# Attention with gathered keys on eight cores: the rotary swap as one fp32 matmul inside the pair step, and other orders of the copies

## The chip, the cores and the metric

The kernel runs on one Trainium2 chip, on all 8 of its cores; each core computes one of 8 batch entries with the same program. The metric is the device time of the slowest core, in microseconds (us). It was 232.93 us in the median of three runs.

## The reference, cut to what matters

One block of cross attention and one linear layer, in fp32. Queries come from 224 rows of x, keys and values from 750 rows of a context. Each query sees at most nine keys: those from seg - 8 to seg.

```python
q_c  = layernorm(x) @ W_dq                       # 224 x 384
kv_c = ctx @ W_kvc                               # 750 x 256
q_nope = q_c @ W_uq   (16 heads x 128)
q_rope = rope(q_c @ W_qr)   (16 heads x 64),  k_rope = rope(kv_c @ W_kr)
scores = (q_nope . (kv_c @ W_uk) + q_rope . k_rope) * scale, masked to the window
out = softmax(scores) @ (kv_c @ W_uv) @ W_o
x = x + out
x = x + layernorm(x) @ binarized(weight).T + bias
```

rope() of a head turns its two halves x1, x2 into x1*cos - x2*sin and x1*sin + x2*cos. The second product of each needs the halves swapped.

## The kernel before

Each engine has its own program, and the engines meet through semaphores. Five stages follow each other. First the 750 context rows are compressed and written as a key table to memory, with their rope part. Second x is normalised and projected to q_c. Third comes the **pair stage**, fourth the **score stage**, and last the value projection, W_o, the second norm and the linear layer.

The precision scheme matters for the counts. A value is split in a high part (rounded by a copy to the type fp32r) and a low part (the rest, by a subtraction), and a product is then three fp32r matmuls, as `three` at line 961 does. Where an operand is left in fp32, one matmul instruction is issued, which the trace shows as two records (line 1090: 72 matmuls, 144 records).

**Pair stage** (loops of p over 8 pairs of heads, and one closing round). TensorE (line 1121) does for pair p: `query(p, 2)`, the rope projection W_qr (3 fp32 matmuls); `query(p, 0)` and `query(p, 1)`, the nope projections of the two heads (3 each); `absorb(p-1)`, the product with W_uk of the pair before (12 fp32r matmuls); and `swap(p)`, which swaps the halves with a permutation matrix PERM, as two fp32r matmuls on the high and the low part of the rope projection (RSP).
ScalarE (line 498) does for p: the high part of the rope projection (line 504); `rotated_high(p-1)`, two copies of the rotated queries (lines 495, 496); the high part of the weight block uk (`split`, line 418), which waits for that block's load; the high part of the nope projection NOPE(p) (515); and the two high parts of the absorbed queries QL(p-1) (522).
VectorE (line 801) does for p: the low part of the rope projection (805), its product with cos (808), `rotated_low(p-1)` (784), the low part of NOPE(p) (815), the low parts of QL(p-1) (822), then `rotate(p)` (790 and twice 797: product with sin, and the sum), and one slice of the mask (718).
The SP queue loads the weights in one written order (qr, uq, uq, uk for each pair) into 8 slots. A block's load is issued when the block eight places before it is used up (`unit`, line 303), so that uk(p) is issued when `absorb(p-2)` has ended. GpSimd takes the low part of uk after ScalarE's high part (line 352), and issues two gathers of key rows for each pair (line 375).

**Score stage** (n over 8 blocks of two tiles). TensorE (line 1188): `keys_t(2n+1)` turns a gathered tile, `turn(n-1)` turns the scores, `score(2n)` (6 products of nope queries, then one of rope and one of the mask), `probs_t(n-2)` turns the probabilities, `keys_t(2n+2)`, `score(2n+1)`, and two `weighted`, the sums over the values (12 matmuls). ScalarE (line 564): `keys_high(2n+1)` (490), `exp(n-1)` (531), `probs_high(n-2)` (552), `keys_high(2n+2)`, `scores_copy(n)` (541), two `sums_high` (557). VectorE (line 870): `softmax_max(n-1)` (841, 843), `keys_low(2n+1)` (779), `softmax_norm(n-1)` (851, 853, 855), `probs_low(n-2)` (862), `keys_low(2n+2)`, two `sums_low` (868). `keys_t(t)` waits for `keys_low(t-1)`, and `weighted` for `probs_low`.

Of the kernel before, what the change touches and what calls it, by code (L numbers as in the profile page):

```python
# [32 lines left out]
GPT = 2  # L33
# [14 lines left out]
BT = 2  # L48
# [93 lines left out]
def program(nc, x, ctx, seg, segg, kvc, kr, dq, uq, uk, qr, uv, wo, ff, ffn, bias, cst, pre, hot, out):  # L142
# [5 lines left out]
    with es:  # L148
        def sb(name, shape, dt=f32):
            return es.enter_context(nc.sbuf_tensor(name, shape, dt))  # L150
# [6 lines left out]
        def sem(name):  # L157
# [51 lines left out]
        QCF = R4F[:, 0:QC_N].rearrange("p (k n) -> p k n", k=KC)  # L209
        o = QC_N  # L210
        NOPE = R4[:, o:o + NOPE_N].rearrange("p (b s n) -> p b s n", b=2, s=2)
        RSP = R4[:, o + NOPE_N:o + NOPE_N + RSP_N].rearrange("p (b s n) -> p b s n", b=2, s=2)
        ROPE = GF[:, 0:NR * HI].rearrange("p (b n) -> p b n", b=NR)
        ROW = GR_[:, NR * HI:NR * TW].rearrange("p (b n) -> p b n", b=NR)
        assert NR * TW <= 2 * KD * N
# [13 lines left out]
        WRAW = sb("w_raw", [128, NW, UW])  # L229
        WHI = sb("w_high", [128, NW, UW], f32r)  # L230
        C = sb("consts", [128, CW])
        PERM = sb("perm", [128, 128], f32r)
        IDENT_R = sb("ident_r", [128, 128], f32r)
        ONE_R = sb("one_r", [128, 2], f32r)
        KL = sb("rope_low_mask", [128, NT, 128], f32r)
# [28 lines left out]
            "tab_mm row_full row_hi row_lo row_t_mm row_t rope_mm row_rt row_rope mean_mm mean_hi mean_lo mean_clear "  # L264
            "w_hi_act w_hi_dve w_hi_pool w_lo_pool w_lo_dve w_sign w_used "
            "x_sum x_chain ln_mean_mm ln_sub ln_sq ln_sqpart ln_sqsum ln_var_mm ln_std ln_ve ln_inv ln_n1 ln_n2 ln_rstd y_hi y_lo y_lo_pool "
            "qc_f nope_hi nope_lo rp_hi rp_lo swap_mm rope_t1 rope_t2 rope_sum qr_hi qr_b qr_lo abs_mm ql_hi ql_lo "
            "kt_mm kt_hi kt_lo s_mm s_copy turn_mm sm_max sm_sub sm_exp sm_sum sm_rec sm_norm pt_mm pt_hi pt_lo pv_mm cs_hi cs_lo "
            "uv_mm att_hi att_lo x_half x_add x_bias alpha_abs alpha_ready ff_sign ff_mm ff_scale ff_add_pool ff_add_dve").split()
        S = {n: sem(n) for n in names}  # L270
# [137 lines left out]
        def _(act):  # L408
# [89 lines left out]
            for p in range(PAIRS + 1):  # L498
                if p < PAIRS:
                    b = 4 * (p % 2)  # L500
                    act.wait_ge(S["w_used"], at("qr", p) + 1)
                    if p >= 2:
                        act.wait_ge(S["swap_mm"], p - 1)
                    act.activation(RSP[:, p % 2, 0, :], psn(b + 1, 0), ACT.Copy).then_inc(S["rp_hi"], 1)
                else:
                    keys_high(0)
                q = p - 1
                if 0 < p < PAIRS:
                    rotated_high(q)
                if p < PAIRS:  # L510
                    split(min(at("qr", p) + NW, at("uk", PAIRS - 1)))
                    act.wait_ge(S["w_used"], at("uq", 2 * p + 1) + 1)
                    if p >= 2:
                        act.wait_ge(S["w_used"], at("uk", p - 2) + 1)
                    act.activation(NOPE[:, p % 2, 0, :], PS[:, b, 0:2 * N], ACT.Copy).then_inc(S["nope_hi"], 1)
                if p:
                    for h in range(2):
                        if h:
                            act.wait_ge(S["w_used"], at("uk", q) + 1)
                        else:  # L520
                            act.wait_ge(S["abs_mm"], q + 1)
                        act.activation(QL[:, 0, :, :, 2 * q + h, :], ps2(4 * (q % 2) + 2 + h).rearrange(grouped_d, q=QG), ACT.Copy).then_inc(S["ql_hi"], 1)
                if p < PAIRS:
                    split(min(at("uq", 2 * p + 1) + NW, at("uk", PAIRS - 1)))

            rotated_high(PAIRS - 1)

            def exp(n):
                w = BT * 128
# [33 lines left out]

            for n in range(NB):
                keys_high(BT * n + 1)
                if n:
                    exp(n - 1)
                if n >= LAG:
                    probs_high(n - LAG)
                if n < NB - 1:  # L570
                    keys_high(BT * n + 2)
                scores_copy(n)
                if n >= LAG:
                    for t in range(BT * (n - LAG), BT * (n - LAG + 1)):
                        sums_high(t)
# [31 lines left out]
        def _(dve):  # L607
# [193 lines left out]
            for p in range(PAIRS + 1):  # L801
                if p < PAIRS:
                    b = 4 * (p % 2)
                    dve.wait_ge(S["rp_hi"], p + 1)
                    dve.tensor_tensor(RSP[:, p % 2, 1, :], psn(b + 1, 0), RSP[:, p % 2, 0, :].bitcast(f32), ALU.subtract).then_inc(S["rp_lo"], 1)
                    if p:
                        dve.wait_ge(S["rope_sum"], p)
                    dve.tensor_tensor(TMP[:, 0, :], psn(b + 1, 0), C[:, C_QC:C_QC + N], ALU.mult).then_inc(S["rope_t1"], 1)
                q = p - 1
                if 0 <= q < PAIRS - 1:  # L810
                    rotated_low(q)
                if p < PAIRS:
                    split(min(at("qr", p) + NW, at("uk", PAIRS - 1)))
                    dve.wait_ge(S["nope_hi"], p + 1)
                    dve.tensor_tensor(NOPE[:, p % 2, 1, :], PS[:, b, 0:2 * N], NOPE[:, p % 2, 0, :].bitcast(f32),
                                      ALU.subtract).then_inc(S["nope_lo"], 1)
                for h in range(2 if p else 0):
                    if h and p == PAIRS - 1:
                        rotate(p)
                        keys_low(0)  # L820
                    dve.wait_ge(S["ql_hi"], 2 * q + h + 1)
                    dve.tensor_tensor(QL[:, 1, :, :, 2 * q + h, :], ps2(4 * (q % 2) + 2 + h).rearrange(grouped_d, q=QG),
                                      QL[:, 0, :, :, 2 * q + h, :].bitcast(f32), ALU.subtract).then_inc(S["ql_lo"], 1)
                if p < PAIRS - 1:
                    rotate(p)
                    window_slot(p)
                    if p == PAIRS - 2:
                        window_slot(p + 1)
                    split(min(at("uq", 2 * p + 1) + NW, at("uk", PAIRS - 1)))

            rotated_low(PAIRS - 1)

            def softmax_max(n):

# [33 lines left out]
                dve.tensor_tensor(CS[:, 1, :, t, :], ps2(pv_bank(t)), CS[:, 0, :, t, :].bitcast(f32), ALU.subtract).then_inc(S["cs_lo"], 1)  # L868

            for n in range(NB):  # L870
                if n:
                    softmax_max(n - 1)
                keys_low(BT * n + 1)
                if n:
                    softmax_norm(n - 1)
                if n >= LAG:
                    probs_low(n - LAG)
                if n < NB - 1:
                    keys_low(BT * n + 2)
# [80 lines left out]
        def _(pe):  # L960
# [132 lines left out]
            def swap(p):  # L1093

                if p == 0:
                    pe.wait_ge(S["perm_ready"], 3)
                pe.wait_ge(S["rp_lo"], p + 1)
                pe.wait_ge(S["rope_t1"], p + 1)
                for z in range(2):
                    last = pe.matmul(psn(4 * (p % 2) + 1, 1), PERM[:, :], RSP[:, p % 2, z, :], start=(z == 0), stop=(z == 1))  # L1100
                last.then_inc(S["swap_mm"], 1)

            def absorb(p):
# [17 lines left out]
            for p in range(PAIRS + 1):  # L1121
                if p < PAIRS:
                    query(p, 2)
                    query(p, 0)
                    query(p, 1)
                else:
                    pe.wait_ge(S["rope_t2"], PAIRS - 1)
                    keys_t(0)
                if p:
                    absorb(p - 1)  # L1130
                if p < PAIRS:
                    swap(p)

            def score(t):

# [3 lines left out]
                    pe.wait_ge(S["s_copy"], n - 1)  # L1139
                if t == 0:  # L1140
                    pe.wait_ge(S["mask_ready"], 1)
                    pe.wait_ge(S["ql_hi"], 2 * PAIRS)
                dst = PS[:, s_bank(n), GPT * ROWS_S * i:GPT * ROWS_S * (i + 1)]
                for zk, zq in ((0, 0), (1, 0), (0, 1)):
                    if t == 0 and zq:
                        pe.wait_ge(S["ql_lo"], 2 * PAIRS)
                    for w in range(1, 1 + KV):
                        queries = QL[:, zq, w - 1, GPT * t:GPT * (t + 1), :, :].rearrange("p g h q -> p (g h q)")
                        pe.matmul(dst, KT[:, t % KTR, (K_LO if zk else K_HI) + w - 1, :], queries, start=(zk == zq == 0 and w == 1), stop=False)  # L1149
                if t == 0:  # L1150
                    pe.wait_ge(S["qr_lo"], PAIRS)
                    pe.wait_ge(S["qr_b"], PAIRS)
                    pe.wait_ge(hot_dma, 16)
                rotated, masked = (z[rows, GPT * t:GPT * (t + 1), :, :].rearrange("p g h q -> p (g h q)")
                                   for z, rows in ((QR_A, slice(0, 2 * R)), (QR_B, K_B)))
                pe.matmul(dst, KT[:, t % KTR, K_ROPE, :], rotated, start=False, stop=False)
                last = pe.matmul(dst, KL[K_B, t, :], masked, start=False, stop=True)
                last.then_inc(S["s_mm"], 1)

            def turn(n):  # L1160
# [188 lines left out]
```

## Time and profile before

| what | before |
|---|---|
| median of 3 runs (range) | 232.93 us (232.79 to 236.67) |
| profiled execution, own time | 235.23 us |
| its span on the slowest core, 5 | 233.4 us |
| spans of the eight cores | 227.5 to 233.4 us |
| TensorE matmul busy | 205.4 us (88%) |
| VectorE, ScalarE, GpSimd busy | 140.0, 116.3, 74.7 us |
| moved by DMA | 41.54 MB |

The span runs from the first to the last instruction of a core; the own time of an execution lies 1.8 us above it. All times of rows are microseconds from the span's start.

### The profile page before, as it was taken

How to read it: one execution, taken by the hardware profiler on the slowest of the kernel's cores; microseconds unless marked ns; L12 is line 12 of the kernel's file. 1: busy time of each engine (PE TensorE's matmuls, PEld its weight loads, DVE VectorE, ACT ScalarE, POOL GpSimd, SP SyncE). 2: the span in 40 equal slices, each digit the busy share in tenths (PEclk: the TensorE clock that was granted, in tenths of full speed). 3: DMA queues.
4: the chain of work that ended last, by engine and by line, in shares of the span. 5: the costliest groups of instructions: out<-in, count | busy, mean ns of one | idle time of the engine just before them, and what ended most of it. 6: DMA issues, size and time to landing. Idle time of an engine off the chain costs nothing.

```text
span 233.4 us, 3781 instructions; the slowest of 8 cores (227.5 to 233.4 us)
## 1 busy us (share of the span) xinstructions
PE 205.4 (88%) x1336; PEld 190.9 (82%) x1336; DVE 140.0 (60%) x304; ACT 116.3 (50%) x239; POOL 74.7 (32%) x81
## 2 busy tenths in 40 slices
PE   0699999989999896998888878899999988699993
PEld 0488888989999895997777767899998877699993
DVE  0002887628887869545777766546323669936685
ACT  0222236425655566546777765357589636502460
POOL 4002111118465668993000000003443565400413
PEclk9999999999999997559999999999999999799999
DMA  5999943577999989500222523236799999200004
GB/s 92 254 306 326 327 182 123 170 192 202 276 278 302 281 272 303 174 0 0 91 94 90 181 91 98 84 100 185 218 305 289 329 333 309 99 4 0 0 3 157
DMA packets 20649, 41.54 MB, mean 178 GB/s; under 512 B 2481, under 2 KB 8480, under 8 KB 20623
## 3 DMA queue, kind: packets, MB, share of 16 engines
q1 hardware_dynamic: 16746, 33.12, 46.1%
q0 software_dynamic: 1312, 5.34, 8.3%
q10 hardware_dynamic: 2572, 2.83, 4.3%
q8 instruction: 11, 0.18, 0.3%
q14 instruction: 8, 0.07, 0.1%
HBM read 38.44 MB, written 2.84 MB: 177 GB/s over the span
## 4 chain that ended last, share of the span: by engine, by line
PE 54%; DVE 20%; DMA 12%; ACT 6%; issue 4%; POOL 1%; ACTq 0%; DVEq 0%
PE ps L1024 9%; PE ps L1228 8%; PE ps L1090 6%; PE ps L962 5%; PE ps L964 4%; PE ps L963 4%; PE ps L1229 4%; DMA key_table<-gathered 3%; DMA w_raw<-in_wo 3%; DMA split_f<-in_ctx 3%; DMA w_raw<-in_uk 2%; DVE probs_t L862 2%; PE ps L1149 2%; PE ps L1269 2%; ACT split L557 2%
## 5 line engine op out<-in xcount | busy, mean ns | idle before, releaser
L352 POOL TENSOR_TENSOR w_low<-w_raw,w_high 128x512 fp32r<-128x512 f32 x32 | 42.8, 1339 | 94.1 <-ACT w_high L418 93.5
L1228 PE MATMUL ps<-heads_split,w_high 128*128 128x448 f32 x128 | 42.8, 389 | 4.4 <-DVE w_low L620 2.8
L1229 PE MATMUL ps<-heads_split,w_low 128*128 128x224 f32 x128 | 34.6, 270 | 0.0
L418 ACT ACTIVATE w_high<-w_raw 128x512 fp32r<-128x512 f32 x40 | 25.1, 630 | 18.2 <-DMA w_raw<-in_wo 13.4
L1024 PE MATMUL ps<-split_f 128*125 128x256 f32 x96 | 26.0, 411 | 8.0 <-DMA split_f<-in_ctx 8.0
L1228 PEld LDWEIGHTS ps<-heads_split,w_high 128*128 128x128 f32 x128 | 24.8, 194 | 8.0 <-DVE w_low L620 3.1
L1090 PE MATMUL ps<-parts,w_raw 128*128 128x224 f32 x144 | 28.6, 353 | 0.0
L1024 PEld LDWEIGHTS ps<-split_f 128*125 128x125 f32 x96 | 18.0, 203 | 11.1 <-DMA split_f<-in_ctx 8.7
L1090 PEld LDWEIGHTS ps<-parts,w_raw 128*128 128x128 f32 x144 | 26.6, 190 | 0.1
L1229 PEld LDWEIGHTS ps<-heads_split,w_low 128*128 128x128 f32 x128 | 25.2, 197 | 0.0
L620 DVE TENSOR_TENSOR w_low<-w_raw,w_high 128x512 fp32r<-128x512 f32 x16 | 14.3, 899 | 16.6 <-ACT w_high L418 16.5
L1149 PE MATMUL ps<-split,parts_split 128*128 128x224 f32 x96 | 16.6, 315 | 0.4 <-DVE rope_low_mask L779 0.4
L375 POOL DMA_INDIRECT gathered_split<-key_table,idx x16 | 15.8, 986 | 3.5 <-issue 2.9
L868 DVE TENSOR_TENSOR split<-ps,split 128x448 fp32r<-128x448 f32 x16 | 9.9, 624 | 10.0 <-ACT split L557 9.6
L1269 PE MATMUL ps<-gathered_split,split 128*128 128x224 f32 x128 | 15.1, 277 | 0.3 <-POOL gathered_split L400 0.3
L1269 PEld LDWEIGHTS ps<-gathered_split,split 128*128 128x128 f32 x128 | 14.6, 192 | 0.6 <-POOL gathered_split L400 0.4
L1149 PEld LDWEIGHTS ps<-split,parts_split 128*128 128x128 f32 x96 | 14.3, 222 | 0.7 <-DVE rope_low_mask L779 0.7
L371 POOL TENSOR_TENSOR gathered<-parts 125x64 f32<-125x64 f32 x12 | 3.6, 318 | 34.5 <-DVE parts L739 34.5
L962 PE MATMUL ps<-probs_t,gathered_split 128*128 128x224 f32 x32 | 9.6, 300 | 4.5 <-DVE probs_t L862 4.5
L490 ACT ACTIVATE parts_split<-ps 128x640 fp32r<-128x640 f32 x16 | 11.3, 706 | 3.8 <-PE ps L1072 3.7
L749 DVE TENSOR_TENSOR gathered_split<-ps,gathered_split 125x256 fp32r<-125x256 f32 x6 | 2.5, 425 | 16.6 <-ACT gathered_split L460 16.5
L1072 PE MATMUL ps<-ident_r,gathered_split 128*128 128x128 f32 x64 | 12.1, 319 | 0.0
(156 smaller groups left out, 457.5 us busy)
## 6 DMA issues: line engine op xcount, KB each, us to landing
w_raw<-in_wo SPq DMA_DIRECT2D x32, 256.0 KB, 6.2
gathered<-in_ffn SPq DMA_DIRECT2D x8, 512.0 KB, 3.6
split_f<-in_ff SPq DMA_DIRECT2D x8, 512.0 KB, 7.5
w_raw<-in_uq SPq DMA_DIRECT2D x16, 192.0 KB, 5.6
split_f<-in_ctx SPq DMA_DIRECT2D x5, 500.0 KB, 13.2
w_raw<-in_uk SPq DMA_DIRECT2D x8, 256.0 KB, 4.9
w_raw<-in_uv SPq DMA_DIRECT2D x8, 256.0 KB, 5.9
w_raw<-in_dq SPq DMA_DIRECT2D x6, 256.0 KB, 14.3
```

Of the source, the lines that this page charges most:

```text
L352: pool.tensor_tensor(WLO[:, u % NW, 0:WIDTH[u]], WRAW[:, u % NW, 0:WIDTH[u]], WHI[:, u % NW, 0:WIDTH[u]].bitcast(f32), ALU.subtract).then_ ...
L375: pool.indirect_dma_start(out=G[:, t, :].bitcast(f32), out_offset=None, in_=table, in_offset=bass.IndirectOffsetOnAxis(ap=IDX[:, t:t + 1], ...
L418: act.activation(WHI[:, u % NW, 0:WIDTH[u]], WRAW[:, u % NW, 0:WIDTH[u]], ACT.Copy).then_inc(S["w_hi_act"], 1)
L620: dve.tensor_tensor(WLO[:, u % NW, 0:WIDTH[u]], WRAW[:, u % NW, 0:WIDTH[u]], WHI[:, u % NW, 0:WIDTH[u]].bitcast(f32), ALU.subtract).then_i ...
L962: pe.matmul(out_, whi, xhi, start=first, stop=False)
L1024: last = pe.matmul(PS[0:CK, 6 + e, 0:KVC], CTX[:, c, CK * k:CK * (k + 1)], KVW[:, k, :], start=(k == 0), stop=(k == KD - 1))
L1072: last = pe.matmul(TURNED_KEYS[:, 1 + w, :], G[:, t, HI + 128 * w:HI + 128 * (w + 1)], IDENT_R[:, :], start=True, stop=True)
L1090: last = pe.matmul(dst, raw_tile(u, k), QCF[:, k, :], start=(k == 0), stop=(k == KC - 1))
L1149: pe.matmul(dst, KT[:, t % KTR, (K_LO if zk else K_HI) + w - 1, :], queries, start=(zk == zq == 0 and w == 1), stop=False)
L1228: pe.matmul(out_, whi, x2, start=first, stop=False)
L1229: return pe.matmul(out_[:, 0:N], wlo, x2[:, 0:N], start=False, stop=final)
L1269: return pe.matmul(psn(ff_bank[m]), w, Y[:, k, z, :], start=(k == 0 and z == 0), stop=(k == KD - 1 and z == 1))
```

## The change

The swap reads the fp32 copy of the rope projection with an fp32 permutation matrix, so that its low part is not formed, and it stands between the two nope projections. The rotated queries of a pair are copied in the pair's own round, behind NOPE, and before the absorbed queries of the pair before. `score` begins with the rope and the mask product, and in its first tile five filling matmuls (`warm(5, 3)`) follow them. In the score stage `probs_high` comes before `exp`, `probs_low` before `softmax_norm`, and `keys_low(2n+1)` before `softmax_max`.

```diff
 # ScalarE, pair p
                     if p >= 2:
                         act.wait_ge(S["swap_mm"], p - 1)
-                    act.activation(RSP[:, p % 2, 0, :], psn(b + 1, 0), ACT.Copy).then_inc(S["rp_hi"], 1)
-                else:
-                    keys_high(0)
-                q = p - 1
-                if 0 < p < PAIRS:
-                    rotated_high(q)
-                if p < PAIRS:
+                    act.activation(RSP[:, p % 2, :], psn(b + 1, 0), ACT.Copy).then_inc(S["rp_copy"], 1)
                     split(min(at("qr", p) + NW, at("uk", PAIRS - 1)))
...
                     act.activation(NOPE[:, p % 2, 0, :], PS[:, b, 0:2 * N], ACT.Copy).then_inc(S["nope_hi"], 1)
+                    rotated_high(p)
+                else:
+                    keys_high(0)
...
-            rotated_high(PAIRS - 1)
...
                 keys_high(BT * n + 1)
+                if n >= LAG:
+                    probs_high(n - LAG)
                 if n:
                     exp(n - 1)
-                if n >= LAG:
-                    probs_high(n - LAG)
 # VectorE, pair p
-                    dve.wait_ge(S["rp_hi"], p + 1)
-                    dve.tensor_tensor(RSP[:, p % 2, 1, :], psn(b + 1, 0), RSP[:, p % 2, 0, :].bitcast(f32), ALU.subtract).then_inc(S["rp_lo"], 1)
+                    dve.wait_ge(S["rp_copy"], p + 1)
...
                     dve.tensor_tensor(TMP[:, 0, :], psn(b + 1, 0), C[:, C_QC:C_QC + N], ALU.mult).then_inc(S["rope_t1"], 1)
-                q = p - 1
-                if 0 <= q < PAIRS - 1:
-                    rotated_low(q)
-                if p < PAIRS:
+                    rotate(p)
                     split(min(at("qr", p) + NW, at("uk", PAIRS - 1)))
...
+                    rotated_low(p)
+                else:
+                    keys_low(0)
+                q = p - 1
                 for h in range(2 if p else 0):
-                    if h and p == PAIRS - 1:
-                        rotate(p)
-                        keys_low(0)
...
                 if p < PAIRS - 1:
-                    rotate(p)
                     window_slot(p)
...
-            rotated_low(PAIRS - 1)
...
             for n in range(NB):
+                keys_low(BT * n + 1)
                 if n:
                     softmax_max(n - 1)
-                keys_low(BT * n + 1)
+                if n >= LAG:
+                    probs_low(n - LAG)
                 if n:
                     softmax_norm(n - 1)
-                if n >= LAG:
-                    probs_low(n - LAG)
 # TensorE
-                pe.wait_ge(S["rp_lo"], p + 1)
+                pe.wait_ge(S["rp_copy"], p + 1)
                 pe.wait_ge(S["rope_t1"], p + 1)
-                for z in range(2):
-                    last = pe.matmul(psn(4 * (p % 2) + 1, 1), PERM[:, :], RSP[:, p % 2, z, :], start=(z == 0), stop=(z == 1))
+                last = pe.matmul(psn(4 * (p % 2) + 1, 1), PERM[:, :], RSP[:, p % 2, :], start=True, stop=True)
...
                     query(p, 2)
                     query(p, 0)
+                    swap(p)
                     query(p, 1)
...
                 if p:
                     absorb(p - 1)
-                if p < PAIRS:
-                    swap(p)
...
+                pe.matmul(dst, KT[:, t % KTR, K_ROPE, :], rotated, start=True, stop=False)
+                pe.matmul(dst, KL[K_B, t, :], masked, start=False, stop=False)
+                if t == 0:
+                    warm(5, 3)
                     pe.wait_ge(S["ql_hi"], 2 * PAIRS)
...
-                pe.matmul(dst, KT[:, t % KTR, K_ROPE, :], rotated, start=False, stop=False)
-                last = pe.matmul(dst, KL[K_B, t, :], masked, start=False, stop=True)
```

## Rows read from the trace of the kernel before

**Rows 1.** Spans and mean granted clock of two cores, cores view
```profile
core 3: 227.5 us, clock 0.985
core 5: 233.4 us, clock 0.963
```
**Rows 2.** Chain that ended last, core 5, 50 to 115: start, us, engine, tile, line
```profile
57.38 3.41 PE ps L1090 x18
...
62.12 0.22 PE ps L1100 x2
...
67.12 5.52 DMA w_raw<-in_uk
...
77.46 0.31 DVE tmp L808
...
77.90 0.45 PE ps L1100 x2
78.35 3.41 PE ps L1090 x18
...
91.22 0.53 PE ps L962
...
109.92 0.37 PE ps L962
```
**Rows 3.** Stretches, core 5: busy us of each engine, granted clock, DMA share, GB/s
```profile
50.00:55.00 5.00, 4.34 (x24) 4.02 (x23) 2.83 (x7) 2.08 (x5) 2.73 (x3) 1.00 0.63 146
...
60.00:65.00 5.00, 5.00 (x34) 5.00 (x33) 4.39 (x10) 3.40 (x7) 2.26 (x3) 1.00 1.02 304
...
91.20:106.70 15.50, 15.29 (x75) 14.58 (x76) 8.32 (x18) 7.62 (x15) 14.86 (x17) 0.57 0.34 104
```
**Rows 4.** Timeline, core 5, start of the pair stage, SP queue and ScalarE
```profile
51.32 0.33 SPq L308 DMA_DIRECT2D w_raw<-in_uk  x1
...
54.35 0.63 ACT L418 ACTIVATE w_high<-w_raw 128x512 fp32r<-128x512 f32 x1 [2.15 <-DMA w_raw<-in_uk]
...
54.88 0.34 ACT L504 ACTIVATE parts_split<-ps 128x224 fp32r<-128x224 f32 x1
```
**Rows 5.** DMA issues on the page: count, KB each, median us to landing
```profile
w_raw<-in_uk SPq DMA_DIRECT2D x8, 256.0 KB, 4.9
```
**Rows 6.** Groups by line, core 5, 52 to 84: count, busy us, mean ns, idle before
```profile
L822 DVE TENSOR_TENSOR split<-ps,split 128x448 fp32r<-128x448 f32 x10 | 5.7, 616 | 0.0
L522 ACT ACTIVATE split<-ps 128x448 fp32r<-128x448 f32 x10 | 5.3, 574 | 0.1
...
L418 ACT ACTIVATE w_high<-w_raw 128x512 fp32r<-128x512 f32 x6 | 3.8, 633 | 3.5 <-DMA w_raw<-in_uk 3.4
...
L495 ACT ACTIVATE heads_split<-turned 64x448 fp32r<-64x448 f32 x6 | 3.7, 613 | 8.3 <-DVE turned L797 8.3
...
L718 DVE TENSOR_TENSOR rope_low_mask<-window,block_mask 7x288 fp32r<-7x288 bf16 x6 | 2.7, 451 | 0.2
```
**Rows 7.** Timeline, core 5, one round of the score stage
```profile
115.89 0.37 PE L962 MATMUL ps<-probs_t,gathered_split 128*128 128x224 f32 x1 [0.37 <-DVE probs_t L862]
...
118.96 0.36 PE L1174 MATMUL ps<-consts,parts 112*128 112x112 f32 x2
...
119.55 0.42 ACT L531 ACTIVATE parts<-parts 112x256 f32<-112x256 f32 x1 [0.81 <-DVE parts L843]
...
119.88 0.74 ACT L552 ACTIVATE probs_t<-ps 64x224 fp32r<-64x224 f32 x2
...
121.01 0.79 DVE L862 TENSOR_TENSOR probs_t<-ps,probs_t 64x224 fp32r<-64x224 f32 x2
...
121.85 0.37 PE L962 MATMUL ps<-probs_t,gathered_split 128*128 128x224 f32 x1 [0.36 <-DVE probs_t L862]
```
**Rows 8.** Stretches, core 1, start of its pair stage, columns as in rows 3
```profile
53.00:54.00 1.00, 0.00 (x0) 0.00 (x0) 0.48 (x2) 0.94 (x3) 0.00 (x0) 1.00 0.79 160
...
56.00:57.00 1.00, 1.00 (x5) 0.89 (x4) 0.71 (x3) 0.51 (x2) 0.73 (x2) 0.50 0.08 16
```

More of the change, by code:

```diff
@@ L211, in program @@
         NOPE = R4[:, o:o + NOPE_N].rearrange("p (b s n) -> p b s n", b=2, s=2)
-        RSP = R4[:, o + NOPE_N:o + NOPE_N + RSP_N].rearrange("p (b s n) -> p b s n", b=2, s=2)
+        RSP = R4F[:, o + NOPE_N:o + NOPE_N + 2 * N].rearrange("p (b n) -> p b n", b=2)
         ROPE = GF[:, 0:NR * HI].rearrange("p (b n) -> p b n", b=NR)
@@ L231, in program @@
         C = sb("consts", [128, CW])
-        PERM = sb("perm", [128, 128], f32r)
+        PERM = sb("perm", [128, 128])
         IDENT_R = sb("ident_r", [128, 128], f32r)
@@ L266, in program @@
             "x_sum x_chain ln_mean_mm ln_sub ln_sq ln_sqpart ln_sqsum ln_var_mm ln_std ln_ve ln_inv ln_n1 ln_n2 ln_rstd y_hi y_lo y_lo_pool "
-            "qc_f nope_hi nope_lo rp_hi rp_lo swap_mm rope_t1 rope_t2 rope_sum qr_hi qr_b qr_lo abs_mm ql_hi ql_lo "
+            "qc_f nope_hi nope_lo rp_copy swap_mm rope_t1 rope_t2 rope_sum qr_hi qr_b qr_lo abs_mm ql_hi ql_lo "
             "kt_mm kt_hi kt_lo s_mm s_copy turn_mm sm_max sm_sub sm_exp sm_sum sm_rec sm_norm pt_mm pt_hi pt_lo pv_mm cs_hi cs_lo "
@@ L816, in _ @@
                                       ALU.subtract).then_inc(S["nope_lo"], 1)
+                    rotated_low(p)
+                else:
+                    keys_low(0)
+                q = p - 1
                 for h in range(2 if p else 0):
-                    if h and p == PAIRS - 1:
-                        rotate(p)
-                        keys_low(0)
                     dve.wait_ge(S["ql_hi"], 2 * q + h + 1)
@@ L1141, in score @@
                     pe.wait_ge(S["mask_ready"], 1)
+                    pe.wait_ge(S["qr_lo"], PAIRS)
+                    pe.wait_ge(S["qr_b"], PAIRS)
+                    pe.wait_ge(hot_dma, 16)
+                dst = PS[:, s_bank(n), GPT * ROWS_S * i:GPT * ROWS_S * (i + 1)]
+                rotated, masked = (z[rows, GPT * t:GPT * (t + 1), :, :].rearrange("p g h q -> p (g h q)")
+                                   for z, rows in ((QR_A, slice(0, 2 * R)), (QR_B, K_B)))
+                pe.matmul(dst, KT[:, t % KTR, K_ROPE, :], rotated, start=True, stop=False)
+                pe.matmul(dst, KL[K_B, t, :], masked, start=False, stop=False)
+                if t == 0:
+                    warm(5, 3)
                     pe.wait_ge(S["ql_hi"], 2 * PAIRS)
-                dst = PS[:, s_bank(n), GPT * ROWS_S * i:GPT * ROWS_S * (i + 1)]
                 for zk, zq in ((0, 0), (1, 0), (0, 1)):
@@ L1146, in score @@
                         pe.wait_ge(S["ql_lo"], 2 * PAIRS)
[L1147 to L1155, printed above, removed]
-                pe.matmul(dst, KT[:, t % KTR, K_ROPE, :], rotated, start=False, stop=False)
-                last = pe.matmul(dst, KL[K_B, t, :], masked, start=False, stop=True)
+                    for w in range(KV):
+                        queries = QL[:, zq, w, GPT * t:GPT * (t + 1), :, :].rearrange("p g h q -> p (g h q)")
+                        last = pe.matmul(dst, KT[:, t % KTR, (K_LO if zk else K_HI) + w, :], queries, start=False, stop=(zq == 1 and w == KV - 1))
                 last.then_inc(S["s_mm"], 1)
```

## The prediction

> **What bounds the kernel now.** I read the cores view first. Core 5 is the slowest, with the lowest mean clock [rows 1]: TensorE runs at 1.2 instead of 2.4 GHz for about (1 - 0.963) x 2 x 233.4 = 17 us on core 5 and (1 - 0.985) x 2 x 227.5 = 7 us on core 3. Then the chain that ended last. It gives three different limits in the part that the change touches.
>
> In the pair stage TensorE is the bound as long as it is fed. A pair is 18 records of projections, 3.41 us, then absorb and the swap, and the swap's two matmuls take 0.11 us each [rows 2]. So absorb is 12 x 0.11 = 1.33, and a pair 3.41 + 1.33 + 0.22 = 4.96 us. Twice the feed fails: at 67.12 the chain passes through a load of uk (5.52 us) and through ScalarE and VectorE until the swap at 77.90 [rows 2]. From the second pair (57.38) to the sixth (78.35) it is 20.97 us, 5.24 a pair. The stretches show why loads are slow: the DMA engines are full (share 1.02) at 60 to 65, while the share was 0.63 at 50 to 55 [rows 3].
>
> At the stage's end absorb of the last pair starts only at 91.22 [rows 2], and for the stretch 91.2 to 106.7 the mean clock is 0.57 [rows 3], so that 13 of 15.5 us lie at 1.2 GHz. The first `weighted` starts at 109.92 [rows 2].
>
> In the score stage a round takes 121.85 - 115.89 = 5.96 us [rows 7], though its TensorE work is smaller. The round is a ring through VectorE: maximum, exp, norm, probs_low, weighted, sums, and again the maximum. `weighted` waits each time for probs_low (line 862), which stands behind the norm.
>
> **The swap.** Before: two matmuls, 0.22 us. After: one fp32 matmul of the same shape as those of line 1090, 3.41 / 9 = 0.38 us. So +0.16 us a pair on TensorE, 5.12 instead of 4.96 when it is never held up. The low part on VectorE goes; it had stood in the chain only where the swap was late. An operation with this tile has no row, but the bounds are close: 0.22 if it ran like fp32r, 0.38 by line 1090, which I take.
>
> **Where it now stands.** The swap needs the ScalarE copy of the rope projection and the cos product, and `query(p, 1)` and absorb(p-1), 2.47 us of work that is ready, now queue behind it. Before, the same wait came after them. The Trainium skill speaks against such a place (TensorE: Matmul & The Clock Gate, "Step-by-step: what each phase is for"): matmuls stay in program order, and only weight loads are pulled ahead. By that rule the waits below are all idle time; without it a pair would stay at 5.12 us. The trace bears it out where the swap waits at 77.90 and the projections of line 1090 follow only then [rows 2].
>
> **First pairs.** On core 5 ScalarE comes to the first copy at the same time as before, and the swap can start some 0.4 us earlier, at 51.5. But `query(0, 1)` comes after it: 51.5 + 0.38 + 1.14 = 53.0 (one query is 3.41 / 3). The load of uk(1) is issued when that query is done; before it was issued at 51.32 and its copy started at 54.35, 3.03 us later [rows 4]. Now it lands at 56.1. ScalarE takes this copy before the rope copy of pair 1, since `split` is written so: 56.1 + 0.53 to 56.6 (54.88 - 54.35, copies overlap a little), rope copy 0.4, cos product 0.31 and 0.13 to the swap [rows 2, 4]: 57.45. TensorE had reached the swap at 53.0 + 2.28 = 55.3 and idles 2.1 us. Then 0.38 + 1.14 + 1.33: the third pair's projections (57.38 before) start at 60.3. That is **+2.9 us**.
>
> **A pair after that.** uk(p) is issued at the end of absorb(p-2), as round p starts, and takes L to land. ScalarE then works off, in its new order, all of: split 0.53, NOPE 0.53, two rotated copies 1.12, two absorbed copies 1.02 [rows 6], each some 0.1 under its row, as neighbours overlap: 3.2 us together. VectorE's last low part 0.66 and the mask slice 0.46 follow [rows 6], then the cos product and its step 0.49, and only then swap(p+1): L + 4.8. After it 0.38 + 1.14 + 1.33 = 2.85, and absorb(p) has ended, which begins round p+2. So two pairs take L + 7.66 us. Before, the swap stood behind absorb, and the same ring went over three rounds.
>
> L is the open cost. Below: 3.03, as at the start with the DMA share at 0.63 [rows 3, 4]. Above: 5.52, with the engines full [rows 2]. The median of all eight is 4.9 [rows 5]. If rounds lengthen, the same bytes are spread over more time, so the engines are no longer full; I take 4.0. Then a pair is 5.83 us, and four take 23.3 instead of 20.97: **+2.35 us** (L = 3.03: +0.4; L = 5.52: +5.4).
>
> The Trainium skill (DMA: Bandwidth & Descriptors, "Latency and other measured facts") has the latency of memory fall from 2 us at high load to 0.2. By it the 5.52 could fall to an estimated 3.7, and four pairs would cost 1.8 us more than before. The trace agrees as far as it goes: 3.03 at the low share.
>
> **End of the pair stage.** Round 6 copies uk(6) and uk(7) before NOPE(6); the second comes a microsecond or so later. So swap(7) starts 4.0 + 1.0 + 4.8 = 9.8 us after round 6 began. TensorE reached it at some 8, and idles about 1.9. Then swap, query, absorb(6), keys (some 0.65, five small matmuls of about 0.11 and the start), absorb(7): absorb(7) ends 14.6 us after the start of round 6. Before it began at 91.22 - 78.35 = 12.9 and would have ended at 14.2 at full clock. So +0.4 from the order. The rope and mask products first, and the five filling matmuls (0.55), lie in the wait for the last absorbed queries: nothing, and +0.5 if that cover is gone.
>
> **The clock.** From the sixth pair to the first `weighted` it was 31.57 us [rows 2]. With 13 us at 1.2 GHz it lost at most 6.5; as part of it was waits of ScalarE and VectorE anyway, I count 5, so 26.6 at full clock and 27.0 after. After the change I expect a stretch at 1.2 GHz again, since the idle 1.9 us remain, but of the length that the fast core has, 7 us [rows 1], costing 3: 30.0, which is **-1.6 us** against core 5. The bounds are 27.0 (-4.6) and 32 (+0.4).
>
> **Score stage.** Now the ring is: weighted (12 matmuls of 0.11 and the step to the next, 1.43), then keys, turn and score until the turning of the probabilities at 118.96 - 115.89 = 3.07, done 0.36 and a hand-over of 0.04 later at 3.47; probs_high 0.74 right away (before it sat behind exp, whose start was 119.55); probs_low 0.79 and 0.05 each of hand-over [rows 7]. The next weighted starts at 5.1. The maximum and its subtraction end at about 4.05, just ahead of probs_low, and the norm falls behind it, over `weighted`, where it has until the next probs_t. `keys_low(2n+2)` now ends 1.26 after the next weighted starts, and its tile is wanted at 1.43: 0.2 us of slack. TensorE's own work is about 4.95, so no more is to be had. A round goes from 5.96 to 5.10, and there are five between the first weighted and the last full one: **-4.3 us**. The bounds are -5 (TensorE alone) and 0, if the slack is missed throughout. The tail after it keeps its order.
>
> **Sum.** +2.9 + 2.35 - 1.6 - 4.3 = -0.65 us. All of this is on the profiled execution (own time 235.23, 2.3 above the median); set on the median it gives **232.3 us**. What comes later is fed by loads that wait for the stages before, so it moves with them.
>
> **Rivals.** *Faster, 227.6.* The loads get quicker (L = 3.6) and the dense rounds at the end keep the clock up: pairs +1.55, end -5.5, so 2.9 + 1.55 - 5.5 - 4.3 = -5.35. For it speaks 3.03 at low load; against it, that every core had a stretch at half clock after idle bits shorter than these. *Slower, 237.4.* The swap's wait does it: with L = 4.65 a pair costs 6.16 (+3.65), and the idle 2.1 us at swap(1) bring the clock down in the midst of the projections. Core 1 shows that: idle at 53 to 54, 0.50 at 56 to 57 [rows 8]; 3.3 us at half clock cost 1.65. The end then costs +0.6: 2.9 + 1.65 + 3.65 + 0.6 - 4.3 = +4.5. It decides from about L = 4.3, as each microsecond of L costs 3. Against it: the loads are less crowded. *The score stage gives only half*, because the norm or keys_low comes late: 234.4. *The pair stage is as before*, because I misread who waits: then only the rest counts, near 227.
>
> **How the numbers follow.** Forecast 0.5; faster rival and pair stage as before, together 0.22; slower rival 0.17; half of the gain 0.11. About 2% (4.7 us) is what a measurement of this kernel can tell from no change: faster 0.22, same 0.60, slower 0.18. The forecast's own range is 229.5 to 235; to leave out only 2 in 10, the range goes into both rivals: 226.5 to 237.5.
>
> **What would show it.** Right: line 1100 waits for the cos product (808) in most rounds, 2 us in round 1 and in round 7; pairs at 5.5 to 6.1 us; rounds of the score stage at 5.1, with exp after probs_high; L near 4. Wrong: no wait before the swap and pairs at 5.1 (the ScalarE order doesn't hold it), L above 5, rounds still near 6, or no stretch at 1.2 GHz at all.

## The result, and the profile after the change

The kernel after the change takes 238.32 us (median of 4 runs, 237.87 to 239.45), the kernel before beside it 234.22 us: a ratio of 1.020, 95% interval 1.011 to 1.030. The profiled execution took 238.67 us, its slowest core 236.8 us. The forecast was 232.3 us with a range up to 237.5. Some executions are disturbed, a few per cent longer at a lower granted clock: every ratio here leaves them out, but the profiles of score_orders, place_only, orders_fp32 and late_window_ropelast come from such executions.

Cores view of after (span, mean granted clock):

```profile
core 5: 234.8 us, clock 0.982
core 6: 236.8 us, clock 0.986
```

The clock is higher than before on core 5 (0.963 in [rows 1]), and the core is longer nonetheless. Core 5 is read on, since the prediction's rows are of that core.

The chain that ended last, after, core 5 (start, us, what):

```profile
57.00 0.62 PE ps L1089 x2
57.62 1.14 PE ps L1080 x6
60.11 4.86 DMA w_raw<-in_uk
65.02 0.51 issue
65.53 0.53 ACT parts_split L509
66.11 0.34 issue
66.46 0.60 ACT heads_split L496
67.05 0.50 ACT split L520
67.58 0.44 DVE split L815
68.12 0.61 DVE split L815
68.76 0.45 DVE rope_low_mask L714
69.23 0.40 DVE tmp L803
69.77 0.62 PE ps L1089 x2
70.38 1.14 PE ps L1080 x6
72.88 5.18 DMA w_raw<-in_uk
```

Read it from one uk load to the next: load 4.86, then ScalarE and VectorE up to the swap at 69.77 (L1089 now), query, absorb, and the next load of the chain at 72.88. That is the two-round ring of the prediction: 72.88 - 60.11 = 12.77 us, against L + 7.66 = 4.9 + 7.66 = 12.6. The work of the ring without the load is 12.77 - 4.86 = 7.91 us. In [rows 2] the chain of the stage passes through one load of uk, at 67.12; here it does so in every other pair.

The same stretch by its swaps, TensorE timeline of core 5 (in brackets the idle time before, and what ended it):

```profile
57.00 0.62 PE L1089 MATMUL ps<-parts,perm 128*128 128x224 f32 x2 [2.45 <-DVE tmp L803]
...
59.92 2.44 PE L1080 MATMUL ps<-parts,w_raw 128*128 128x224 f32 x12
62.97 0.62 PE L1089 MATMUL ps<-parts,perm 128*128 128x224 f32 x2 [0.61 <-DVE tmp L803]
...
69.77 0.62 PE L1089 MATMUL ps<-parts,perm 128*128 128x224 f32 x2 [1.43 <-DVE tmp L803]
...
75.73 0.62 PE L1089 MATMUL ps<-parts,perm 128*128 128x224 f32 x2 [0.60 <-DVE tmp L803]
```

Pairs take 5.97, 6.80 and 5.96 us in turn. The 6.80 comes out of the load. The 5.97 does not, as the timelines of ScalarE and of VectorE show for the pair from 57.00 to 62.97:

```profile
58.79 0.55 ACT L509 ACTIVATE parts_split<-ps 128x448 fp32r<-128x448 f32 x1 [2.36 <-PE ps L1080]
59.23 0.60 ACT L495 ACTIVATE heads_split<-turned 64x448 fp32r<-64x448 f32 x1
59.73 0.59 ACT L496 ACTIVATE heads_split<-turned 64x448 fp32r<-64x448 f32 x1
60.22 1.01 ACT L520 ACTIVATE split<-ps 128x448 fp32r<-128x448 f32 x2
...
65.00 0.63 ACT L418 ACTIVATE w_high<-w_raw 128x512 fp32r<-128x512 f32 x1 [3.38 <-DMA w_raw<-in_uk]
```

```profile
60.78 1.16 DVE L815 TENSOR_TENSOR split<-ps,split 128x448 fp32r<-128x448 f32 x2
61.97 0.45 DVE L714 TENSOR_TENSOR rope_low_mask<-window,block_mask 7x288 fp32r<-7x288 bf16 x1
62.43 0.39 DVE L803 TENSOR_TENSOR tmp<-ps,consts 128x224 f32<-128x224 f32 x1
```

No load's copy (L418) stands between swap and swap. ScalarE waits 2.36 us for the query behind the swap (58.79), then works through the nope copy, two rotated and two absorbed copies; VectorE follows with the low parts, the mask slice and the cos product, which lets the next swap go. Swap to swap in one round: 1.79 to the nope copy, 4.18 more to the swap, 5.97 in all. This ring holds with any load. On core 5 the two rings take turns as the loads do: the copies of uk start 4.9, 2.5, 5.2 and 2.8 us after the issues at 60.11, 66.08, 72.88 and 78.84. The long loads are the ones in the ring; why they are long in every other round was not found out. On cores 2, 6 and 7 the turns are less regular: core 2 has swaps at 69.27, 75.29 and 81.36, two short rounds in a row.

The swap's group from the page of after, which is that of core 6, and the issues of uk on core 5 (DMA view; compare [rows 5]):

```profile
L1089 PE MATMUL ps<-parts,perm 128*128 128x224 f32 x16 | 4.9, 390 | 8.1 <-DVE tmp L803 8.0
...
w_raw<-in_uk SPq DMA_DIRECT2D x8, 256.0 KB, 4.0
```

The swap shows two records, 0.39 us each in the mean. TensorE idled 8.1 us in front of the eight swaps of core 6, the slowest, 8.0 of them for the cos product.

Stretches of core 5, first after, then before (columns as in [rows 3]):

```profile
44.00:82.00 38.00, 31.99 (x183) 29.99 (x181) 24.17 (x51) 17.29 (x38) 16.29 (x15) 1.00 0.72 215
82.00:122.00 40.00, 33.50 (x238) 31.43 (x238) 26.04 (x59) 22.56 (x48) 25.65 (x26) 0.96 0.52 157
```

```profile
44.00:82.00 38.00, 36.68 (x223) 35.99 (x222) 28.72 (x64) 19.32 (x42) 19.57 (x18) 1.00 0.88 252
82.00:122.00 40.00, 35.40 (x230) 33.26 (x230) 26.39 (x65) 24.84 (x52) 21.76 (x23) 0.83 0.43 134
```

In the pair stage TensorE loses 4.7 us of work (36.68 to 31.99) at the same full clock. In the next stretch the clock has gained: (1 - 0.83) x 2 x 40 = 13.6 us at 1.2 GHz before, some 3 us after.

A score round, TensorE, ScalarE and VectorE of core 5 after:

```profile
121.34 0.37 PE L952 MATMUL ps<-probs_t,gathered_split 128*128 128x224 f32 x1
...
124.53 0.36 PE L1163 MATMUL ps<-consts,parts 112*128 112x112 f32 x2
...
126.56 0.37 PE L952 MATMUL ps<-probs_t,gathered_split 128*128 128x224 f32 x1
```

```profile
124.92 0.75 ACT L548 ACTIVATE probs_t<-ps 64x224 fp32r<-64x224 f32 x2 [0.61 <-PE ps L1163]
125.70 0.42 ACT L527 ACTIVATE parts<-parts 112x256 f32<-112x256 f32 x1
```

The round is 126.56 - 121.34 = 5.22 us against 5.96 in [rows 7]; exp (L527) now follows probs_high (L548), and the idle time before `weighted` is gone.

### The profile page after: what moved, and what is told of

Its sections match the earlier page's. It is cut to its first block, busy times and chain, and to the rows that moved or that the text cites. A ratio compares the mean times of both kernels' runs of the same rounds, so it can differ in the third digit from the quotient of the medians.

```text
span 236.8 us, 3790 instructions; the slowest of 8 cores (231.2 to 236.8 us)
## 1 busy us (share of the span) xinstructions
PE 207.4 (88%) x1341; PEld 189.4 (80%) x1341; DVE 142.3 (60%) x296; ACT 116.2 (49%) x239; POOL 76.4 (32%) x81
## 4 chain that ended last, share of the span: by engine, by line
PE 55%; DVE 18%; DMA 14%; ACT 7%; issue 3%; SPq 1%; POOL 0%
PE ps L1217 8%; PE ps L1014 7%; PE ps L1080 6%; DMA split_f<-in_ctx 5%; DMA w_raw<-in_uk 5%; PE ps L952 5%; PE ps L1045 4%; PE ps L1218 4%; PE ps L954 4%; PE ps L953 4%; DMA w_raw<-in_wo 3%; DVE probs_t L852 3%; ACT probs_t L548 2%; PE ps L1146 2%; PE ps L1258 2%
## 5 line engine op out<-in xcount | busy, mean ns | idle before, releaser
L418 ACT ACTIVATE w_high<-w_raw 128x512 fp32r<-128x512 f32 x40 | 25.0, 628 | 24.8 <-DMA w_raw<-in_uk 12.6
L1014 PE MATMUL ps<-split_f 128*125 128x256 f32 x96 | 30.4, 456 | 7.0 <-DMA split_f<-in_ctx 6.9
L1080 PE MATMUL ps<-parts,w_raw 128*128 128x224 f32 x144 | 30.6, 360 | 0.0
L1014 PEld LDWEIGHTS ps<-split_f 128*125 128x125 f32 x96 | 19.8, 224 | 12.6 <-DMA split_f<-in_ctx 9.9
L1080 PEld LDWEIGHTS ps<-parts,w_raw 128*128 128x128 f32 x144 | 27.2, 194 | 0.2
L616 DVE TENSOR_TENSOR w_low<-w_raw,w_high 128x512 fp32r<-128x512 f32 x16 | 13.7, 861 | 15.4 <-ACT w_high L418 15.1
L375 POOL DMA_INDIRECT gathered_split<-key_table,idx x16 | 16.8, 1052 | 3.8 <-issue 2.9
L1146 PE MATMUL ps<-split,parts_split 128*128 128x224 f32 x96 | 13.4, 275 | 0.0
L1146 PEld LDWEIGHTS ps<-split,parts_split 128*128 128x128 f32 x96 | 12.0, 191 | 0.0
L1089 PE MATMUL ps<-parts,perm 128*128 128x224 f32 x16 | 4.9, 390 | 8.1 <-DVE tmp L803 8.0
## 6 DMA issues: line engine op xcount, KB each, us to landing
split_f<-in_ctx SPq DMA_DIRECT2D x5, 500.0 KB, 12.6
```

What stands on the lines that cost most here:

```text
L375: pool.indirect_dma_start(out=G[:, t, :].bitcast(f32), out_offset=None, in_=table, in_offset=bass.IndirectOffsetOnAxis(ap=IDX[:, t:t + 1], ...
L418: act.activation(WHI[:, u % NW, 0:WIDTH[u]], WRAW[:, u % NW, 0:WIDTH[u]], ACT.Copy).then_inc(S["w_hi_act"], 1)
L616: dve.tensor_tensor(WLO[:, u % NW, 0:WIDTH[u]], WRAW[:, u % NW, 0:WIDTH[u]], WHI[:, u % NW, 0:WIDTH[u]].bitcast(f32), ALU.subtract).then_i ...
L1014: last = pe.matmul(PS[0:CK, 6 + e, 0:KVC], CTX[:, c, CK * k:CK * (k + 1)], KVW[:, k, :], start=(k == 0), stop=(k == KD - 1))
L1080: last = pe.matmul(dst, raw_tile(u, k), QCF[:, k, :], start=(k == 0), stop=(k == KC - 1))
L1146: last = pe.matmul(dst, KT[:, t % KTR, (K_LO if zk else K_HI) + w, :], queries, start=False, stop=(zq == 1 and w == KV - 1))
```

## The experiments

"Pairs" below is swap(1) to swap(7), six pairs; "start of scores" is swap(7) to the first `weighted`; both are read from the timelines. The kernels ran in three groups, each beside its own runs of the kernel before, so ratios are compared, not times.

**Which half of the change costs.** score_only: the kernel before with the score stage of after, that is its two orders below and score() with rope and mask first and the five filling matmuls. pair_only: after, with the score stage of before.

```
 # ScalarE                        # VectorE
                                  +    keys_low(BT * n + 1)
                                       if n: softmax_max(n - 1)
 +    if n >= LAG: probs_high     -    keys_low(BT * n + 1)
      if n: exp(n - 1)            +    if n >= LAG: probs_low
 -    if n >= LAG: probs_high          if n: softmax_norm(n - 1)
                                  -    if n >= LAG: probs_low
```

> The kernel before with only the score stage's part of the change (probs_high before exp, probs_low before the norm, keys_low before the maximum, rope and mask product first with five filling matmuls). Ring theory (all the loss is in the pair stage): the rounds of the score stage go from 5.96 to 5.2 us on every core, swaps stay where they were, time -3.5 to -4.5 us against before, ratio 0.980 to 0.985. Rival (the faster rounds only come out since the pair stage left more loaded or warmer, or are given back to the loads of the later stages): rounds at 5.2 but the time within 1 us of before.

> The changed kernel with the score stage of before; only the pair step is changed. Ring theory: rounds of the score stage back at 5.96, swap(7) as late as in the changed kernel, some 7 us later than before, time +7 to +9 us, ratio 1.030 to 1.040. Rival (the two parts interact through the clock or the loads): not the sum of the two, ratio under 1.02.

score_only: ratio 1.002 (0.996 to 1.008); the expected gain did not come, and its rival was right about the time. Rounds are 5.2 us, but the start of scores grew from 19.3-20.0 to 21.5-23.7 us. pair_only: 1.046 (1.037 to 1.056, from three executions), more than the 1.030 to 1.040 expected, with swap(7) at 95 to 100 us as in after. The pair half is the loss. The score half has its gain in the rounds and loses it at their start when it stands alone. The chain of waits of score_only, core 5, shows where:

```profile
95.07 1.59 DVE split L822 x3
...
96.70 0.93 DVE heads_split L784
...
97.83 0.53 PE ps L1148
```

L1148 is the rope product of score(0); it now opens the scores and waits 1.60 us on this core, 1.4 to 2.6 on all eight, for the last rotated low part (L784), which VectorE of before makes last of all in its pair stage. The clock goes with it: 10.2 to 13.7 us at 1.2 GHz on each core between 82 and 122, against 6.8 on the middle core before.

**The orders without the new score().** score_orders: before with the diff above, score() unchanged.

> The kernel before with only the new orders of ScalarE and VectorE in the score stage; score() keeps the nope products first and has no filling matmuls. Theory (rope first is what costs in score_only, because with the pair step of before the last rotated low part is VectorE's last work of that stage; TensorE waits for it with everything behind it and then stays longer at 1.2 GHz): from swap(7) to the first weighted some 19 to 20 us as before, not 22 to 23 as in score_only, rounds 5.2, time -3.5 us, ratio 0.98 to 0.99. Rival (the new orders themselves delay the first tiles): 22 us again and ratio 1.00.

Ratio 0.976 (0.970 to 0.982, from three executions), rounds 5.2 us, start of scores 17.2 to 20.2 us. So the two orders are worth 2.4%, and rope and mask first, with the filling matmuls behind them, cost about all of that where the pair stage is the old one. The two were not tried apart.

**Which part of the pair step costs.** place_only: before, its two-part swap kept, only the place changed. fp32_only: before, with the fp32 swap at its old place and no low part.

```
 # place_only                 # fp32_only
      query(p, 0)             -  dve.tensor_tensor(RSP[:, p % 2, 1, :], ...)   # low part
 +    swap(p)                 -  for z in range(2):
      query(p, 1)             -      last = pe.matmul(..., RSP[:, p % 2, z, :], ...)
      ...                     +  last = pe.matmul(..., RSP[:, p % 2, :], start=True, stop=True)
      absorb(p - 1)
 -    swap(p)
```

> The kernel before, with the swap placed between the two nope projections of its pair, still as two rounded products with a low part made by VectorE. Theory (swap position builds a one-round ring swap to swap, which costs the loss): swap(1) to swap(7) on core 5 comes to 39 to 42 us against 32.9 before, swap(1) shows an idle time of about 2 us, and the time is 237 to 242 us, at least 1% above the kernel before. Rival (the fp32 product itself or the changed rotation is what costs): the pairs keep 5.5 us, 33 us in all, and the time stays within 1% of the kernel before.

> The kernel before with only the swap as one fp32 matmul and without the low part of its operand; place and orders of before. Theory: TensorE 0.16 us more for a pair, VectorE 0.39 less; pairs without a wait 5.1 instead of 4.97, late swaps earlier by 0.3; time within 1 us of before, ratio 0.995 to 1.005. Rival (the fp32 matmul itself is the dear part): swap(1) to swap(7) longer by over 2 us.

place_only: 1.047 (1.036 to 1.057, from two executions), as large a loss as pair_only's by moving one call. The two took 245.3 and 247.3 us, more than the 237 to 242 expected. TensorE timeline of core 5, its swaps, and VectorE between them:

```profile
63.56 0.45 PE L1100 MATMUL ps<-parts_split,perm 128*128 128x224 f32 x2 [1.46 <-DVE tmp L808]
...
70.17 0.45 PE L1100 MATMUL ps<-parts_split,perm 128*128 128x224 f32 x2 [1.40 <-DVE tmp L808]
```

```profile
67.64 0.38 DVE L790 TENSOR_TENSOR tmp<-ps,consts 128x224 f32<-128x224 f32 x1
68.06 0.78 DVE L797 TENSOR_TENSOR turned<-tmp 64x224 f32<-64x224 f32 x2
...
69.64 0.38 DVE L808 TENSOR_TENSOR tmp<-ps,consts 128x224 f32<-128x224 f32 x1
```

From swap(1) on every pair takes 6.6 to 6.7 us on this core, without turns and at full clock: a one-round ring, longer than that of after by 0.6 to 0.7 us. The rows show why. VectorE works in one row from the low part of NOPE (65.77) to the cos product: in before's order the rotation stands there, 1.23 us from 67.64 to the mask slice at 68.87, and then the swap's low part, 0.31 us more (69.33 to 69.64). In after the rotation falls into VectorE's wait for NOPE, and the two rotated copies of ScalarE, 0.99 us (59.23 to 60.22), stand in the ring instead: 1.23 + 0.31 - 0.99 = 0.55 us of the difference. So moving the call closes a ring with either order, not the same ring. fp32_only: 0.997 (0.993 to 1.002); its pairs are 5.13 us (61.56, 66.68, 71.81 on core 5), the 5.12 of the prediction. The fp32 product does no harm, and no gain of it can be told either.

**The swap behind absorb again, all else as after.** swap_last.

```
      query(p, 0)
 -    swap(p)
      query(p, 1)
      ...
      absorb(p - 1)
 +    swap(p)
```

> The changed kernel with swap(p) put back behind absorb(p-1) on TensorE, the fp32 swap and all orders of ScalarE and VectorE kept. Ring theory (the swap's place puts query(p,1) and absorb into the ring): the ring no longer holds query(p,1); a pair falls from 6.4 to 6.7 us to 5.2 to 5.6, and the time by 4 to 7 us against the changed kernel, ratio to before 0.985 to 1.0. Rival (the orders of ScalarE and VectorE are the cause, not the place): pairs stay above 6 us, ratio still 1.01 or more.

1.013 (1.006 to 1.020), pairs 34 to 35 us (5.7 each), swaps wait mostly 0.3 to 0.4 us. This came between expectation and rival: it gives back 0.7% of after's 2.0%, less than place_only would suggest, and the two intervals overlap. The start of scores, 17.1 to 22.7 us against 18.6 to 19.0 in after, takes part of the gain away. With the swap late, the rotation in its own pair puts the rotated copies (64.46 to 65.48 on core 5) between it and the next swap. Behind swap(7), absorb(7) waits 1.5 to 2.8 us, on most cores by the trace for the low part of NOPE (L807), which now follows the rotation. TensorE of core 0:

```profile
95.80 0.34 PE L952 MATMUL ps<-parts_split,w_high 128*128 128x224 f32 x1 [1.54 <-DVE parts_split L807]
```

On six cores 6.8 us and more at 1.2 GHz follow. The rope product itself waits on no core here.

**The two rings apart.** The first two kernels are after with one move each. split_late moves ScalarE's copy of uk a round later, which takes the load out of the ring. window_early moves VectorE's mask slice from behind absorb's low parts to behind the rotation, into an idle bit of VectorE. late_and_window does both.

```
 # split_late, ScalarE                                 # window_early, VectorE
      act.activation(RSP[:, p % 2, :], ...)                 rotate(p)
 -    split(min(at("qr", p) + NW, at("uk", PAIRS - 1)))  +  if p < PAIRS - 1: window_slot(p) ...
 +    if p: split(at("uk", p if p == PAIRS-1 else p-1))     ... absorbed low parts
      ...                                                -  window_slot(p) ...
 -    split(min(at("uq", 2 * p + 1) + NW, ...))
```

> The changed kernel with ScalarE's high copy of uk(p) taken one round later, when its load has long landed; nothing else. Two-ring theory (a ring of 5.97 us without loads, and the ring through the load that adds 0.8 to 1.3 us in every second round and 2 us at swap(1)): no wait of ScalarE for uk is left, all pairs go to 5.97, swap(1) waits for next to nothing, and the time falls 4 to 6 us against the changed kernel, ratio to before 0.995 to 1.005. Prediction as it stood (the only ring is L + 7.66 over two rounds): with L gone from the ring pairs fall to 5.1, the time by 9 us or more, ratio 0.98. Rival (loads don't matter, the ring of 5.97 is all): the same as the changed kernel, ratio 1.02.

> The changed kernel with the mask slice moved to where VectorE waits for the NOPE copy, behind rotate(p). Ring theory: the slice (0.45 us) lies in both rings, so each of six rounds is 0.45 shorter: swap(1) to swap(7) 2.7 us less than in the changed kernel, shortest round 5.5 instead of 5.97; ratio to before 1.00 to 1.01. Rival (loads alone set the rounds): no change in the rounds that wait for a load.

> The changed kernel with both: the uk copy a round later and the mask slice in VectorE's waiting time. Ring theory: every round 5.97 - 0.45 = 5.5, swap(7) near 89, as in the kernel before; score stage as in the changed kernel (18 to 19 us from swap(7) to the first weighted, rounds 5.2): time 4 to 6 us under before, ratio 0.975 to 0.985. Rival (something else steps in at 5.97, as TensorE's order with the low weights from GpSimd): rounds stay near 6, ratio near 1.00.

split_late: 0.999 (0.992 to 1.006). TensorE timeline of core 5, swaps:

```profile
56.22 0.62 PE L1088 MATMUL ps<-parts,perm 128*128 128x224 f32 x2 [0.65 <-DVE tmp L802]
...
62.20 0.62 PE L1088 MATMUL ps<-parts,perm 128*128 128x224 f32 x2 [0.62 <-DVE tmp L802]
```

The turns are gone: pairs of 6.0 us on all eight cores, and the wait in front of swap(1) is 0.65 instead of 2.45. This is the one-round ring bare. The order of that copy alone is worth about 2% of the time (0.999 against 1.020). window_early: 1.005 (1.001 to 1.010); pairs fall from 39-42 to 37.3-39 us; short rounds are now 5.4 to 5.7 us, but the turns stay, since the load is still in its ring. late_and_window: 0.977 (0.972 to 0.982), and in a second group 0.973 (0.966 to 0.981). TensorE and VectorE of core 5:

```profile
55.26 0.62 PE L1089 MATMUL ps<-parts,perm 128*128 128x224 f32 x2 [0.19 <-DVE tmp L802]
...
60.65 0.62 PE L1089 MATMUL ps<-parts,perm 128*128 128x224 f32 x2
...
63.57 2.44 PE L1080 MATMUL ps<-parts,w_raw 128*128 128x224 f32 x12
66.10 0.62 PE L1089 MATMUL ps<-parts,perm 128*128 128x224 f32 x2
```

```profile
65.57 0.38 DVE L802 TENSOR_TENSOR tmp<-ps,consts 128x224 f32<-128x224 f32 x1
```

The load is out of the ring, and a pair is 5.4 us. The view lists no wait from the second swap on, as it leaves out the shortest, but the one-round ring still holds the pair, 0.3 us above fp32_only's 5.13. The twelve records of line 1080 start 0.19 us apart (18 in 3.41 us, [rows 2]), so they are through 2.27 us after 63.57, at 65.84. The cos product ends at 65.95, and the swap starts 0.15 later, just as in after (62.43 + 0.39, swap at 62.97). That is 0.26 of the 0.3 us. In the first of its two profiles no core had a stretch at 1.2 GHz from 44 to 122.

**Which version is best.** orders_fp32: score_orders with the fp32 swap, at its old place. late_window_ropelast: late_and_window with before's score().

> The kernel before with the other ACT and VectorE orders in the score stage and the swap as one fp32 product, in its old place; score() unchanged. If the two gains add: rounds of 5.2 us in the score stage, pairs of 5.13 us, swap(7) by 91 us, and 229.5 to 231 us, ratio about 0.973 to the kernel before. Rival (the shorter pair stage only moves waiting to the score stage's start, as with the fp32 swap alone): ratio 0.976 to 0.985.

> The kernel after with the load's copy one round later, the mask slice ahead, and score() again with the rope and mask products last, as before. If beginning with rope costs time because the first score round waits for the last rotated part: swap(7) to the first weighted round 17 to 18.5 us and 227 to 228.5 us, 0.5 us or more below late_and_window. Rival (with the early swap the rotated part is there in time, so the order is free): within 0.5 us of late_and_window and the same stretch of 18 to 19 us.

> The same kernel as late_and_window, on this chip beside late_window_ropelast and orders_fp32: 228 to 230 us, ratio 0.97 to 0.98 to the kernel before, pairs of 5.4 us.

orders_fp32 0.975 (0.965 to 0.985, from two executions), late_window_ropelast 0.969 (0.961 to 0.977, from three), late_and_window_2 0.973 (0.966 to 0.981, from four). The three can't be told apart: all are 2.5 to 3% faster than before. With the pair step of after the rotated part is there in time, and rope first costs nothing that can be measured; with that of before it cost some 2.5%. The simplest of these versions, with calls exchanged on ScalarE and VectorE only, is score_orders.

## Why the prediction was wrong

**A pair after that** is the step that failed, in two places: the load term L was too small, and a limit was left out. Its ring (L + 7.66 over two rounds) is in the trace, with 7.91 in place of 7.66. Four pairs, from the projections at 59.92 to those at 85.78, took 25.86 us (6.47 each), against 23.3 predicted and 20.97 before: **+4.9, not +2.35**.

First, L. Its mean of 4.0 was right (3.9 over four loads on core 5), but the ring took the long ones, since long and short loads alternate with the round. In place of L = 4.0 stood 4.86 and 5.18. The two turns of the ring are 4.86 + 7.91 = 12.77 and 5.18 + 7.91 = 13.09, together the 25.86. So on core 5 the loads account for 2.0 of the 2.5 us that were missing, and the ring's other work for 0.5.

Second, a ring without a load was overlooked: swap, query, nope copy, rotated and absorbed copies, low parts, mask slice, cos product, swap. The numbers for it stood in the text: 0.38 + 1.14 for swap and query, and the 4.8 of ScalarE and VectorE less the split of 0.53, make 5.8; measured 5.97. So the floor of a pair was 6.0, not 5.12, and the lower bound L = 3.03 with "+0.4" could not come about. Even the forecast's own 5.83 lay below it: with L = 4.0 throughout, four pairs would have taken 23.9. split_late shows that ring bare, and place_only the like of it in the old order.

The other terms, on the same core:

- *First pairs.* Predicted +2.9, the third pair's projections at 60.3 and an idle time of 2.1 us. Measured: projections at 59.92 (+2.54) and 2.45 us idle. The mechanism was right, and its time nearly, in part by luck: the first swap of this execution began at 50.52, 1.0 us before the 51.5 assumed, and from it to the projections it was 9.4 us instead of 8.8. The uk load was issued at 52.31 and its copy started at 55.56, 3.25 us later.
- *End and clock.* Predicted together -1.6, that is 30.0 us. From 85.78 to the first `weighted` at 116.12 it is 30.34 us against 31.57: -1.2. The sum came near by luck, as its parts missed in opposite directions: the wait before swap(7) was 2.88 us instead of 1.9 and began near the stage's end, and core 5 had some 3 us at 1.2 GHz instead of 7.
- *Score stage.* Predicted 5.10 a round, -4.3. Measured 5.22, five rounds in 26.1 us: **-3.75**. The mechanism was right. The 0.1 us more stand on TensorE: `weighted` starts at 121.34 and the keys' matmuls only at 122.87, 1.53 later instead of 1.43.
- *Swap.* 0.16 us more per pair on TensorE: confirmed by fp32_only's 5.13.

Together: 2.54 + 4.89 - 1.23 - 3.75 = +2.45 us at the fifth round on core 5, instead of -0.65; its span grew by only 1.4, so the tail gave a microsecond back, for a reason that stays open. The other thing left out is the choice of core. Core 5 had the most to win from the clock, 13.6 us at 1.2 GHz before, as core 0 had; the six others had 6.8 or less there. Over the eight cores the first `weighted` moved from 109.4 to 116.5 us on average, +7.1, and less the rounds' 3.75 that is +3.4 us; the medians differ by 4.1.

*Program order.* The rule of the Trainium skill that the prediction named (TensorE: Matmul & The Clock Gate, "Step-by-step: what each phase is for") held. In front of the swaps at 57.00, 62.97 and 69.77 TensorE idles, though the three matmuls (six records) of query(p, 1) behind them are ready, and these start right after the swap. *Load latency.* The Trainium skill (DMA: Bandwidth & Descriptors, "Latency and other measured facts") has memory latency fall with the load. On core 5 the median of uk fell from 4.9 to 4.0 us and the DMA share of 44 to 82 from 0.88 to 0.72, so the trace agrees in direction; it helped little, as the loads in the ring stayed at 4.9 to 5.2, far above the 3.7 estimated.

**Rivals.** The slower one (237.4) was nearest to the outcome and had the right place, the swap's wait; its L of 4.65 was about what the ring saw, but the one-round ring isn't in it. With its own L four pairs would have taken 24.6 us; they took 25.86. Its clock part came on cores 2, 6 and 7 (about 3.4 us at 1.2 GHz from 57 to 64), not on the other five. The faster rival's dense end came (less time at 1.2 GHz) and was outweighed. That the pair stage stays as before, and that only half of the score gain comes, are both refuted: pairs +1 us and more, rounds 5.2 on every core.

## What to carry to other kernels

When an instruction is moved ahead of work on its queue, look for every ring that closes through it, in one round and in two, with a load and without, and take the longest; write each as start to start of the moved instruction. Where a ring runs over two rounds, use the duration of those loads which fall in it, not the mean of all. And take the gain from a clock dip for each core, not for the slowest alone: the others limit the time as soon as that one improves.

## What the runs showed of the hardware

- A short wait can be followed by a stretch at the lower clock, and isn't always. In after the waits before swap(1) were 2.24, 2.04 and 2.35 us on cores 2, 6 and 7, and about 3.4 us at 1.2 GHz followed; on core 5 the wait was 2.45 us and the clock stayed at 2.4 GHz. Core 6, stretches (columns as in [rows 3]):

```profile
58.00:61.00 3.00, 1.23 (x5) 1.22 (x6) 0.93 (x3) 0.87 (x2) 2.02 (x3) 0.91 0.90 300
61.00:64.00 3.00, 3.00 (x13) 2.84 (x13) 1.56 (x4) 1.55 (x4) 1.36 (x2) 0.52 0.62 161
```

- Loads of one shape (256 KB, the same queue) took 2.5 to 5.2 us from issue to their copy on core 5 of after, all four issued within 19 us.
- A matmul of an fp32 operand (128x128 by 224 columns) takes two records that start 0.19 us apart in a dense stretch, an fp32r matmul of the same shape one record of 0.11 us. In the swap's place this made a pair 5.13 us instead of 4.97 (fp32_only and before, core 5).
